# A mixer over eight sequences: where silu's table is loaded, the order of TensorE's projections, and one product given to GpSimd

**Trace summary.** The page is one execution under the profiler, slowest core; times in us unless marked ns, Lnnn a source line. Parts: engine busy times, 40 slices in busy tenths (PEclk is TensorE's granted clock), DMA queues, the critical chain, the costliest instruction groups (busy, mean ns, idle before and its releaser), DMA issues.

```text
span 1055.2 us, 28612 instructions
## 1 busy us (share of the span) xinstructions
PE 964.5 (91%) x10976; PEld 706.4 (67%) x10976; DVE 829.0 (79%) x1612; ACT 699.1 (66%) x1219; POOL 635.6 (60%) x504
## 2 busy tenths in 40 slices
PE   5989899999984779999999999999999999999986
PEld 2656666665663567677777777777777777777753
DVE  3587877777764688888888888888889888888852
ACT  4686687577661467776866857767767668577642
POOL 1433532542541688677877877877878778778710
PEclk9999999999997799999999999999999999999997
DMA  3300000000002110101111101101011111111000
GB/s 115 125 5 6 2 6 6 2 6 5 4 4 82 32 26 17 32 16 27 23 27 22 27 17 32 27 17 32 18 26 35 34 23 36 27 32 36 19 11 20
DMA packets 21009, 27.90 MB, mean 26 GB/s; under 512 B 3276, under 2 KB 13068, under 8 KB 20492
## 3 DMA queue, kind: packets, MB, share of 16 engines
q1 hardware_dynamic: 20876, 26.08, 9.8%
HBM read 8.28 MB, written 2.10 MB: 10 GB/s over the span
## 4 chain that ended last, share of the span: by engine, by line
PE 33%; POOL 13%; issue 10%; DVE 8%; ACT 3%; POOLq 0%; DVEq 0%; ACTq 0%
PE f_bank L1015 13%; POOL f_rnorm L1357 5%; PE f_bank L1156 4%; PE f_bank L1177 4%; PE f_bank L1057 4%; POOL f_rot L1361 3%; POOL f_rot L1349 2%; DVE f_hT_part L1399 2%; PE f_bank L1141 2%; DVE f_ssq L1487 2%; PE f_bank L1043 2%; PE f_bank L1133 2%; ACT f_probs L1264 2%; PE f_bank L1169 1%; POOL f_rstd L1335 1%
## 5 line engine op out<-in xcount | busy, mean ns | idle before, releaser
L1349 POOL TENSOR_TENSOR f_rot<-f_rot,f_by_sin 128x512 f32<-128x512 f32 x128 | 168.9, 1324 | 117.0 <-DVE f_by_sin L1480 116.9
L600 POOL TENSOR_SCALAR_AFFINE_SELECT m_AG<-m_AG 128x512 f32<-128x512 f32 x128 | 96.4, 776 | 170.9 <-DVE m_AG L762 170.9
L1357 POOL TENSOR_TENSOR f_rnorm<-f_ssq_c,f_half_neg 128x16 f32<-128x16 f32 x64 | 187.5, 2929 | 5.3
L1015 PE MATMUL f_bank<-f_wqkv_part,f_hT_part 128*128 128x512 f32 x576 | 169.9, 432 | 2.9 <-issue 2.9
L1015 PEld LDWEIGHTS f_bank<-f_wqkv_part,f_hT_part 128*128 128x128 f32 x576 | 105.7, 192 | 45.7 <-issue 27.5
L1361 POOL TENSOR_TENSOR f_rot<-f_rot,f_rnorm 128x1024 f32<-128x1024 f32 x64 | 121.8, 1904 | 9.2
L762 DVE TENSOR_TENSOR m_AG<-m_G,m_decay 128x512 f32<-128x512 f32 x128 | 82.3, 684 | 44.7 <-PE m_G L430 40.2
L1529 DVE TENSOR_REDUCE f_top<-f_bank 128x4 f32<-128x512 f32 x128 | 87.8, 686 | 26.5 <-PE f_bank L1177 26.4
L1477 DVE TENSOR_TENSOR f_rot<-f_bank,f_cos_t 128x512 f32<-128x512 f32 x128 | 87.5, 684 | 20.7 <-ACT f_sq L1257 18.3
L1257 ACT ACTIVATE f_sq<-f_bank 128x512 f32<-128x512 f32 x128 | 75.8, 592 | 36.4 <-PE f_bank L1015 29.8
L1270 ACT ACTIVATE f_V_here<-f_bank 128x512 f32<-128x512 f32 x64 | 38.3, 599 | 83.1 <-PE f_bank L1015 83.0
(11 more groups left out here) (160 smaller groups left out, 2239.8 us busy)
## 6 DMA issues: line engine op xcount, KB each, us to landing
f_V_prev<-f_V_here SPq DMA_DIRECT2D x112, 130.0 KB, 2.3
f_w<-wf SPq DMA_DIRECT2D x2, 1557.0 KB, 7.0
X<-x SPq DMA_DIRECT2D x8, 256.0 KB, 2.8
out<-X SPq DMA_DIRECT2D x8, 256.0 KB, 2.3
m_w_whole<-wm SPq DMA_DIRECT2D x1, 1096.0 KB, 6.7
const<-consts SPq DMA_DIRECT2D x1, 816.0 KB, 4.5
m_of_i<-m_cum_parts SPq DMA_DIRECT2D x48, 8.0 KB
m_of_j<-m_cum_parts SPq DMA_DIRECT2D x48, 8.0 KB
```

The source lines that it names most:

```text
L600: pool.affine_select(ag, ag, pattern=[[0, NT], [1, P]], compare_op=ALU.is_ge, fill=0.0, base=0, channel_multiplier=-1).then_inc(causal_don ...
L1015: mm = pe.matmul(out, stationary(a), moving(b), start=(i == 0), stop=(i == 2))
L1349: pool.tensor_tensor(rot[:, u % 2, part], rot[:, u % 2, part], by_sin[:, part], ALU.add).then_inc(rot_done[0], 1)
L1357: pool.tensor_tensor(rnorm[:, :], ssq_c[:, :], half_neg[:, :], ALU.pow).then_inc(rnorm_done[0], 1)
```

**Starting point.**

| what | before |
| --- | --- |
| time, median of 3 runs | 1056.95 us (1053.62 to 1057.31) |
| time of the profiled execution | 1056.93 us |
| its span | 1055.2 us |
| busy: PE, DVE, ACT, POOL | 964.5, 829.0, 699.1, 635.6 us |
| mean granted clock of TensorE | 0.975 |
| table loads of ScalarE in the mixer at L531 (silu) | 8, 1283 ns each |
| first and last start of these loads | 15.8 and 283.7 us |
| issue to landing of a 130 KB transfer (median, f_V_prev) | 2.3 us |

**Reference program.**

```python
def mixer(inp):                      # inp = layernorm(x); the result is added to x
    x = inp.reshape(B, T, H, ch)
    logA = einsum('hoc,bthc->btho', W_logA, x)[..., 0] + b_logA[:, 0]
    XBC = silu(einsum('hoc,bthc->btho', W_XBC, x) + b_XBC)
    X, Bm, Cm = XBC[..., :ch], XBC[..., ch:ch + N], XBC[..., ch + N:]
    cum = cumsum(swapaxes(logA, 1, 2), axis=-1)
    A_ss = where(causal, exp(cum[..., :, None] - cum[..., None, :]), 0.0)
    G = einsum('bihn,bjhn->bhij', Cm, Bm)
    Y = einsum('bhij,bjhc->bihc', A_ss * G, X)
    gate = einsum('hoc,bthc->btho', W_gate, x) + b_gate
    return (gate * Y).reshape(B, T, D) @ W_out.T + b_out
```

**Change tried.**

- ScalarE runs a silu on one column of the weights, into a new tile that nobody reads, behind the last exponentials of a sequence and ahead of the copy to XT, where another sequence follows.
- TensorE projects B1 and B3 ahead of the last quarter of the sequence before, not behind it, and the gate ahead of the output projection.
- GpSimd multiplies `from_start` by `gate` at the fifth step into a new tile; VectorE takes psI times that tile in place of two products.
- VectorE does Y x gate first, mixes ahead of the next norm, adds the output behind the gate, and finishes the third part of the cumulated decay ahead of X's bias.

```diff
--- before.py
+++ after.py
@@ -123,6 +123,8 @@
         gate = sb("m_gate", [P, T])
         y_gated = sb("m_y_gated", [P, T])
         y_inter = sb("m_y_inter", [P, T - P])
+        from_gate = sb("m_from_gate", [P, T - P])
+        silu_first = sb("m_silu_first", [P, 1])
         x_plus = sb("m_x_plus", [P, T])
 
         psP = [ctx.enter_context(nc.psum_tensor(f"m_ring{i}", [P, 512], F32)) for i in range(2)]
@@ -165,7 +167,8 @@
         g_full, ag_done, y_full = counted("g_full", MH), counted("ag_done", MH), counted("y_full", MH)
         causal_done = counted("causal_done", MH)
         bt_done, xf_done, delta_done = counted("bt_done", 6), counted("xf_done", 1), counted("delta_done", 3)
-        state_done, i_full, mix_done = counted("state_done", 3), counted("i_full", 1), counted("mix_done", 4)
+        state_done, i_full, mix_done = counted("state_done", 3), counted("i_full", 1), counted("mix_done", 3)
+        from_gate_done = counted("from_gate_done", 1)
         plus_done, o_full, x1_done = counted("plus_done", 1), counted("o_full", 1), counted("x1_done", 1)
         x1T_full, xT2_done = counted("x1T_full", 1), counted("xT2_done", 1)
 
@@ -206,7 +209,7 @@
             "dve": [norm_done[n][k] for n in range(2) for k in ("mean", "centred", "ve", "xn")]
                    + [norm_done[1]["csq"], part_done, gate_done, cum_done, rest_done, xb_done, ag_done,
                       xf_done, delta_done, state_done, mix_done, x1_done],
-            "pool": [norm_done[0]["rstd"], norm_done[1]["rstd"], plus_done, causal_done],
+            "pool": [norm_done[0]["rstd"], norm_done[1]["rstd"], plus_done, causal_done, from_gate_done],
             "sp": [rows_done],
         }
 
@@ -380,10 +383,9 @@
                         at = (W_B if k == "B" else W_C) + p * P
                         filled(pe.matmul(bank[:, :], w_whole[r, at:at + P], xnT[r, :], start=True, stop=True), name)
 
-                project("B0 B2 B4 B6")
+                project("B0 B2 B4 B6 B1 B3")
                 if before:
                     intra(BATCHES - 1, s - 1)
-                project("B1 B3")
                 bank = ring_wait_free(pe, "X", s)
                 for t in range(NT):
                     mm = pe.matmul(bank[:, t * P:(t + 1) * P], xnT[:, t * P:(t + 1) * P],
@@ -394,10 +396,10 @@
                     for c in range(NT - 1):
                         inter(c, s - 1, True)
                 project("C4 C6 C1 C3 C5 C7")
+                has(pe, mix_done, s, -2)
+                pe.matmul(psY[:, :], w_whole[:, W_G:W_G + D], xnT[:, :], start=True, stop=True).then_inc(gate_full[1], 1)
                 if before:
                     project_out(s - 1)
-                has(pe, mix_done, s, 0)
-                pe.matmul(psY[:, :], w_whole[:, W_G:W_G + D], xnT[:, :], start=True, stop=True).then_inc(gate_full[1], 1)
 
                 def chunk_sums():
 
@@ -562,6 +564,8 @@
                         xnT_of(s + 1)
                     if after and k == LOG_A_AT:
                         log_a_of(s + 1)
+                    if after and k == MH // 2 - 1:
+                        act.activation(silu_first[:, :], w_rest[:, W_BB - W_SPLIT:W_BB - W_SPLIT + 1], ACT.Silu)
                     if before and k == TURN_AT:
                         second_norm(s - 1)
 
@@ -605,6 +609,12 @@
                         inverse_root(1, s - 1)
                     if k == 3:
                         residual()
+                    if k == 4:
+                        has(pool, start_done, s)
+                        has(pool, gate_done, s)
+                        has(pool, mix_done, s, 0)
+                        pool.tensor_tensor(from_gate[:, :], from_start[:, P:], gate[:, P:],
+                                           ALU.mult).then_inc(from_gate_done[1], 1)
 
             over_sequences(pool, lambda: inverse_root(0, 0), body, lambda: inverse_root(1, NB - 1))
 
@@ -652,16 +662,14 @@
             def combine(s, step):
 
                 if step == 0:
+                    has(dve, y_full, s)
+                    has(dve, gate_done, s)
+                    dve.tensor_tensor(y_gated[:, :], psY[:, :], gate[:, :], ALU.mult).then_inc(mix_done[1], 1)
+                else:
                     has(dve, i_full, s)
-                    has(dve, start_done, s)
-                    dve.tensor_tensor(y_inter[:, :], psI[:, 0:T - P], from_start[:, P:], ALU.mult).then_inc(mix_done[1], 1)
-                    has(dve, gate_done, s)
-                    has(dve, mix_done, s, 1)
-                    dve.tensor_tensor(y_inter[:, :], y_inter[:, :], gate[:, P:], ALU.mult).then_inc(mix_done[1], 1)
-                else:
-                    has(dve, y_full, s)
-                    dve.tensor_tensor(y_gated[:, :], psY[:, :], gate[:, :], ALU.mult).then_inc(mix_done[1], 1)
-                    has(dve, mix_done, s, 3)
+                    has(dve, from_gate_done, s)
+                    dve.tensor_tensor(y_inter[:, :], psI[:, 0:T - P], from_gate[:, :], ALU.mult).then_inc(mix_done[1], 1)
+                    has(dve, mix_done, s, 2)
                     dve.tensor_tensor(y_gated[:, P:], y_gated[:, P:], y_inter[:, :], ALU.add).then_inc(mix_done[1], 1)
 
             def add_output(s):
@@ -730,28 +738,28 @@
                 has(dve, rest_done, s, 1)
                 dve.tensor_copy(part2[:, :], rest1[:, :]).then_inc(part_done[1], 1)
                 dve.tensor_copy(cum_parts[32:32 + MH, :], rest1[:, :]).then_inc(part_done[1], 1)
+                has(dve, part_done, s, 2)
+                dve.tensor_tensor(rest2[:, :], rest1[:, :], part2[:, :], ALU.subtract).then_inc(rest_done[1], 1)
+                has(dve, rest_done, s, 2)
+                dve.tensor_copy(cum_parts[64:64 + MH, :], rest2[:, :]).then_inc(part_done[1], 1)
                 bank = ring_wait_full(dve, "X", s)
                 has(dve, xs_done, s, 0)
                 dve.tensor_tensor(x_biased[:, :].rearrange("p (t d) -> p t d", d=D),
                                   bank[:, :].rearrange("p (t d) -> p t d", d=D),
                                   bias_x[:, :].unsqueeze(1).broadcast_to([P, NT, D]), ALU.add).then_inc(xb_done[1], 1)
-                has(dve, part_done, s, 2)
-                dve.tensor_tensor(rest2[:, :], rest1[:, :], part2[:, :], ALU.subtract).then_inc(rest_done[1], 1)
-                has(dve, rest_done, s, 2)
-                dve.tensor_copy(cum_parts[64:64 + MH, :], rest2[:, :]).then_inc(part_done[1], 1)
+                if before:
+                    combine(s - 1, 0)
+                    combine(s - 1, 1)
                 if after:
                     dve.wait_ge(s_x, (s + 2) * 16)
                     norm(0, s + 1, 0)
                     norm(0, s + 1, 1)
-                if before:
-                    combine(s - 1, 0)
-                    combine(s - 1, 1)
-                    add_output(s - 1)
                 has(dve, gate_full, s)
                 has(dve, mix_done, s, 0)
                 dve.tensor_scalar(gate[:, :], psY[:, :], w_rest[:, W_BG - W_SPLIT:W_BG - W_SPLIT + 1], None,
                                   ALU.add).then_inc(gate_done[1], 1)
                 if before:
+                    add_output(s - 1)
                     has(dve, x1_done, s - 1)
                     norm(1, s - 1, 0)
                 for k in range(MH // 2):
```

**Effect.** The kernel needs nearly the same time, 0.43% less.

The changed kernel took 1053.95 us (median of 8 runs, 1050.08 to 1054.88), the kernel before 1057.49 us (8 runs, 1053.62 to 1060.1). The ratio is 0.9957, 95% interval 0.9937 to 0.9976: faster by 0.43%, between 2.5 and 6.7 us. Timed again on another occasion it was 1053.36 against 1057.35 us, ratio 0.9968 (0.9955 to 0.998).

What follows compares the result with a forecast made beforehand. The prediction took ScalarE's chain between sequences as the bound, its gain capped by the decay rows' transfers: seven meetings at 1.0 us plus 0.6 at the end, 7.6 us, rounded down, giving 1050.0 us, range 1045.5 to 1055.0.

Steps and rivals of the forecast that it cites:

- The place of the gain: ScalarE between sequences: silu's load (1.28 us) and a 0.2 us instruction fit into 1.51 us idle; first real silu 1.28 us earlier.
- The cap by the transfers: Where sequences meet: SyncE's twelve transfers of decay rows hold the differences and ScalarE's second load, limiting each meeting to 1.0 us.
- the third part of the decay: Cumulated decay rows between sequences: VectorE's new order lets this part leave at most 0.4 us earlier.
- The end of the mixer: Behind the last sequence: VectorE drops one 0.56 us product, counted as 0.6 us gained.
- GpSimd's new product: GpSimd in the mixer: the product falls in a stretch where GpSimd idles; no cost entered in the sum.
- The sum: Whole kernel: 7.0 us from seven meetings plus 0.6 us at the end, 7.6 us, rounded down.
- The strongest way to the other side: Each sequence pays about 1.3 us more through another table load or slower VectorE; kernel near 1066 us; slower given 0.05.

**Why the prediction was right in direction and too large in size.**

The measured outcome is 1053.95 us against 1057.49, 0.43% faster. Its main cause has two parts. The work itself became about 10 us shorter: in the sequences in which TensorE's clock stayed up, ScalarE's loads of the exponential's table, one a sequence, lie 36.40 us apart in place of 37.68, and the mixer's end is 1.27 us shorter. Much of this was given back by TensorE's clock, which fell to half (a drop) in thin steps a few us behind the place where one sequence meets the next: 7.7 us lost in the changed kernel's trace, 1.5 us in that of the kernel before. Three small products more for TensorE a sequence, in the idle times of its first two steps, left no drop in the mixer's steps. They took the changed kernel from 1053.36 to 1045.37 us on one chip, and between two other profiled executions the time fell from 1053.65 to 1047.28 us, all of it ahead of the layers (which start at 326.54 in place of 333.07 us); that shows the second part.

- **The place of the gain** was forecast right. Silu's table load (1.28 us) was to fit into ScalarE's 1.51 us of idle time ahead of the first projection. It did: the first silu follows the last exponentials by 3.22 us (165.63 to 168.85) in place of 4.50 (165.92 to 170.42). The Trainium skill, page "ScalarE: Activation LUTs", section "What ACT_TABLE_LOAD costs", gives 1283 ns for the load, as measured here (1283 ns in every case), and 1380 ns more for a drain at each switch. The trace shows no such drain in either place: the exponential's load starts with the last silu's end (179.32 and 179.33), and the first exponentials come 1.30 us later; where page and trace differ, the trace decides. The same page of the Trainium skill, section "Table sets: the hidden batching unit", has copies in every set; the trace agrees, the copy to XT came right behind the one-column silu without a load.
- **The cap by the transfers** failed. I held that the exponential's table load could not start before TensorE's differences, which wait for the rows that SyncE brings, and so gave 1.0 us to a meeting. In the trace the load started at 179.33, with the end of the last silu, and the differences at 179.62: the load ran under the wait (TensorE stood 0.64 us), and a meeting gained the full 1.28. The kernel before showed it already: its last silu ended at 180.89 (179.59 + 1.30) and the load began at 180.90, so it followed the silu and not the differences. That the 0.64 us were a wait for the rows is read from the code, since the profile names no releaser: besides the rows the first differences wait for two PSUM banks, and the last silu that reads them ended at 177.58. I also let the third part of the decay leave up to 0.4 us earlier through VectorE's new order. The last transfer was issued at 177.63 in place of 177.75, though the whole meeting lay 0.29 us earlier (165.63 in place of 165.92 for the last exponentials), so nothing came of that. VectorE had the third part ready ahead of its turn in the queue in the kernel before too (174.59, its first transfer at 175.71).
- **The end of the mixer** was undersized: 0.56 us of a dropped product, rounded to 0.6, where 1.27 us were measured, since Y x gate moved under TensorE's state products too (318.73, while they ran from 318.41 to 319.97).
- **GpSimd's new product** cost nothing that the trace shows: 1008 ns, eight times, and VectorE's product of decay and G (AG in the rows) stayed at 684 ns on average.
- **The sum** is the step that failed. It took every microsecond off the chain as one off the time and TensorE's clock as given. I had 7.6 us, rounded to 7; the chain gave 10, the clock took back enough to leave 3.7 in the two traces and 3.5 in the medians (4.5 by the ratio). Two errors with opposite signs kept the time inside my range of 1045.5 to 1055.0: with the 7.6 us of my sum and the 6.2 us that the clock cost by the traces, the kernel would have ended near 1056, above the range. That it ended inside is luck. The strongest way to the other side, as I put it, named a second table load and a slower VectorE; neither came, and the clock was not named.
- **Which part did it.** The one-column silu alone gave 0.57 us for a meeting (1054.96 us), all the rest without it 0.00 (1059.8 us, the time of before within the interval), both together 1.28. The silu frees ScalarE earlier; B1 and B3 ahead of the last quarter keep it fed: with the silu alone ScalarE stood for 0.21 and 0.88 us in a meeting until TensorE's projections came, in the changed kernel for 0.38 at the second of these places. The difference, 0.71 us, is what the silu alone lacks of the 1.28. That it is B1 and B3, and not another of the moves, is read from these waits; no run has them alone.

The clock is told by the rows: behind two steps in which TensorE idled 0.3 to 0.6 us at a time between short products, the granted clock fell from 1.0 to 0.5 (from 2.4 to 1.2 GHz) and the same G products took 2.08 in place of 1.16 us. The Trainium skill, page "TensorE: Matmul & The Clock Gate", section "A second HAM failure mode: psum-queue depth-cycling", describes a like case in another kernel, with bf16 products of 512 columns: TensorE was idle for short times between groups of matmuls so often that the clock swung between its two levels. The trace agrees for the fp32 products of 128 columns here, and filling those idle times ended the drops in the mixer's steps. The kernel before has such idle times too (0.59 and 0.61 us ahead of the G products of its second and third step), and its medians fell by 4.1 us with the same three products.

What stays open: why one sequence drops and the next, with the same instructions, does not; and whether the changed kernel is more prone to it than the kernel before. Its profile had five drops in the mixer's steps and a second one three, the profile before one; but the kernel before with the one-column silu alone had four, and the changed kernel without it, its sequences as long as before, had three. The granted clock over the whole kernel points to the changed kernel: its median was 0.963 and 0.962 on two occasions (15 runs), that of the kernel before 0.969 and 0.970 (30 runs on two chips). With the extra products in both kernels the medians differ by 7.3 us (4 and 6 runs, spread over 4.5 and 5.3 us) and not by 10, so a part of some 2 to 3 us is not accounted for outside the traces. Nor does the clock order all times: with the extra products the execution with the highest granted clock, 0.979, took 1047.62 us, and the three others, at 0.974 and 0.975, took 1042.89 to 1045.70 us.

**What to carry to other kernels.**

A change that shortens the waits of a chain should be judged by its undisturbed repeats first (here 37.68 to 36.40 us), and then by the granted clock of TensorE in the thin stretches, since the time may not show what the chain gained. Where TensorE idles often between small products, a few products into a bank that nobody reads can be worth more than the change under study: 8.0 us in the medians here, against some 4. A table load goes where ScalarE idles anyway, but pays in full only if the engine that feeds ScalarE has its products ready ahead.

**What the runs showed that I had not expected.**

- Three extra products a sequence (0.49 to 0.70 us each as the timeline shows them) cost 0.02 us in a sequence (36.42 against 36.40) and made the kernel 8.0 us faster.
- One short drop of the clock costs a sequence 0.9 to 1.5 us, a longer one 2.0 to 2.4 us (distances of 37.29 to 37.78 and 38.62 against 36.40; 39.19 against 37.68 before, 39.64 and 40.09 against 37.68 in the changed kernel without the one-column silu).
- The same instructions in the same order meet a drop in different sequences from one execution to the next: near 75, 112, 150, 222 and 297 us in one profile, near 147, 185 and 256 us in another.
- ScalarE loads the exponential's table 0.29 us ahead of the differences that its first exponential waits for (179.33 and 179.62), so the load hides in a wait of TensorE for the rows of the decay.
